# The first linear layer of the third adjacency product in three rounded passes, in a four-layer graph network

**Profiler page.** One profiled execution on the slowest core, in us unless ns is written; L12 is line 12 of the kernel. 1 busy time (PEld: TensorE's weight loads), 2 busy tenths in 40 slices (PEclk: granted clock), 3 DMA queues, 4 the chain that ended last, 5 costly groups with the idle time before them and its releaser, 6 DMA issues.

```text
span 1740.8 us, 19567 instructions
## 1 busy us (share of the span) xinstructions
PE 1729.7 (99%) x7800; PEld 1408.3 (81%) x7800; DVE 1172.1 (67%) x1221; ACT 993.7 (57%) x1271; POOL 0.2 (0%) x4
## 2 busy tenths in 40 slices
PE   9999999999999999999999999999999999999998
PEld 4477888888888888888888888888888888888887
DVE  6988796856555446555465547554497667899996
ACT  1476775344466457756564446554464446667775
POOL 0000000000000000000000000000000000000000
PEclk9999999999999999999999999999999999999999
DMA  9998986455655556455555646464656657999994
GB/s 377 421 385 330 374 331 245 166 187 200 219 219 194 190 195 257 159 198 215 197 185 207 222 172 264 168 215 175 227 209 219 223 210 293 371 362 353 381 384 174
DMA packets 66538, 438.40 MB, mean 252 GB/s; under 512 B 7056, under 2 KB 11280, under 8 KB 14224
## 3 DMA queue, kind: packets, MB, share of 16 engines
q1 hardware_dynamic: 62336, 434.93, 66.4%
q10 hardware_dynamic: 4112, 2.23, 0.4%
HBM read 435.03 MB, written 2.10 MB: 251 GB/s over the span
## 4 chain that ended last, share of the span: by engine, by line
PE 95%; DVE 2%; DMA 1%; ACT 1%; issue 0%; SPq 0%; DVEq 0%; ACTq 0%
PE ps_main L1212 18%; PE ps_main L1214 18%; PE ps_main L1213 18%; PE ps_part L1214 10%; PE ps_part L1212 10%; PE ps_part L1213 10%; PE ps_rows L1256 4%; PE ps_main L1246 3%; PE ps_h L1250 1%; PE ps_h L1251 1%; PE ps_h L1252 1%; DVE acc L946 1%; DMA first_t<-in_first 1%; PE ps_h L1212 0%; PE ps_h L1214 0%
## 5 line engine op out<-in xcount | busy, mean ns | idle before, releaser
L1202 DVE TENSOR_TENSOR pool<-land,pool 128x2048 fp32r<-128x2048 f32 x362 | 825.8, 2289 | 410.8 <-ACT pool L804 280.2
L804 ACT CAST pool<-land 128x2048 fp32r<-128x2048 f32 x298 | 568.0, 1912 | 345.0 <-PE ps_part L1214 195.7
L1212 PE MATMUL ps_main<-pool,x_hi 128*128 128x512 f32 x1412 | 556.0, 394 | 0.6 <-DVE pool L1202 0.5
L1214 PE MATMUL ps_main<-pool,x_lo 128*128 128x512 f32 x1412 | 549.7, 389 | 0.0
L1213 PE MATMUL ps_main<-pool,x_hi 128*128 128x512 f32 x1412 | 549.6, 389 | 0.0
L1212 PEld LDWEIGHTS ps_main<-pool,x_hi 128*128 128x128 f32 x1412 | 265.3, 188 | 55.5 <-issue 1.2
L1214 PEld LDWEIGHTS ps_main<-pool,x_lo 128*128 128x128 f32 x1412 | 265.1, 188 | 55.5
L1213 PEld LDWEIGHTS ps_main<-pool,x_hi 128*128 128x128 f32 x1412 | 265.3, 188 | 54.1 <-issue 1.0
L1212 PE MATMUL ps_part<-pool,x_hi 128*128 128x512 f32 x760 | 300.0, 395 | 0.0
L1214 PE MATMUL ps_part<-pool,x_lo 128*128 128x512 f32 x760 | 295.9, 389 | 0.0
L1213 PE MATMUL ps_part<-pool,x_hi 128*128 128x512 f32 x760 | 295.8, 389 | 0.0
(11 more groups left out here) (143 smaller groups left out, 927.6 us busy)
## 6 DMA issues: line engine op xcount, KB each, us to landing
land<-in_at SPq DMA_DIRECT2D x320, 1024.0 KB, 4.9
land<-in_a SPq DMA_DIRECT2D x64, 1024.0 KB, 5.6
land<-in_a_rows SPq DMA_DIRECT2D x24, 1024.0 KB, 8.6
x_res<-in_x SPq DMA_DIRECT2D x7, 256.0 KB, 12.1
out<-h ACTq DMA_DIRECT2D x7, 256.0 KB, 5.5
land<-in_at SPq DMA_DIRECT2D x4, 256.0 KB, 5.7
land<-in_at SPq DMA_DIRECT2D x2, 512.0 KB, 7.7
agg<-in_xt SPq DMA_DIRECT2D x4, 256.0 KB, 13.7
```

Of the source, the lines that this page charges most:

```text
L804: nc.scalar.copy(pool[:, HI[v], :], loaded(v)).then_inc(act_groups, 1)
L1202: nc.vector.tensor_tensor(pool[:, RAW[v], :], loaded(v), pool[:, HI[v], :].bitcast(F32), ALU.subtract).then_inc(lo_done, 1)
L1212: nc.tensor.matmul(bank[:, :], tile(hi, jt), block_hi, start=t.first and j == 0, stop=False)
L1214: return nc.tensor.matmul(bank[:, :], tile(lo, jt), block_hi, start=False, stop=t.final and j == GJ - 1)
```

**Starting point.**

- median of three runs: 1742.97 us
- the profiled execution: 1742.68 us
- its span: 1740.8 us
- TensorE busy: 1729.7 us (99%)
- VectorE busy: 1172.1 us (67%)
- ScalarE busy: 993.7 us (57%)
- DMA: 438.40 MB, mean 252 GB/s
- chain that ended last: TensorE 95%, VectorE 2%, DMA 1%, ScalarE 1%

**Computes.**

```python
x = _layernorm(x + _L0_gnn_ref(...))        # product 0: scaled adj @ x, then W, relu
x = _layernorm(x + _L1_gnn_ref(...))        # product 1: adj @ h / deg, W_self, W_neigh
# third layer: products 2 to 6
def _mlp(x, W1, b1, W2, b2, W3, b3):
    a = jax.nn.leaky_relu
    x = a(x @ W1 + b1, NEG_SLOPE)
    x = a(x @ W2 + b2, NEG_SLOPE)
    return a(x @ W3 + b3, NEG_SLOPE)
u, v = (u_node_feats, v_node_feats)
for _ in range(NUM_ROUNDS):                 # 3 rounds; the last u isn't needed
    v = _mlp(uv_adj_mat @ u, uv_W1, uv_b1, uv_W2, uv_b2, uv_W3, uv_b3)
    u = _mlp(vu_adj_mat @ v, vu_W1, vu_b1, vu_W2, vu_b2, vu_W3, vu_b3)
# fourth layer: products 7 and 8
X_in = _message(X, A, W_in)
X_out = _message(X, A.T, W_out)
```

**Patch.** In the third product, `agg` gets a high part (ScalarE, step `agg_hi`, into `h1_hi`) and a low part (VectorE, step `agg_lo`, into `h1_lo`), and the first layer takes three rounded passes over them. The weight `uv_W1` is split too, with the other layers' weights, in the middle of the second product; its parts lie in the first tables' memory, which is free by then. The planner's chain has the two steps more, `lin1` has a cost of 690 in place of 860, and `agg_hi` may start only when the second layer of the chunk before is done.

```diff
-    MLP_IN: [("DVE", "agg", 690), ("PE", "lin1", 860), ("ACT", "act1", 1420), ("DVE", "low1", 690), ("PE", "lin2", 690),
+    MLP_IN: [("DVE", "agg", 690), ("ACT", "agg_hi", 620), ("DVE", "agg_lo", 690), ("PE", "lin1", 690), ("ACT", "act1", 1420), ("DVE", "low1", 690), ("PE", "lin2", 690),
...
-        until = {"lin1": "act2", "act1": "lin2", "act2": "rows" if kind == MLP_NORM else "lin3"}.get(name)
+        until = {"agg_hi": "lin2", "lin1": "act2", "act1": "lin2", "act2": "rows" if kind == MLP_NORM else "lin3"}.get(name)
...
+        w_lo |= {"uv_W1": tile_of(first_r, 1), "uv_W3": sb("w_lo_uv_W3", [P, P], F32R)[:, :]}
+        w_hi = {name: sb("w_hi_" + name, [P, P], F32R)[:, :] for name in LAYERS if name != "uv_W1"}
+        w_hi["uv_W1"] = tile_of(first_r, 0)
...
+                if step == "agg_hi":
+                    act.wait_ge(agg_done, e + 1)
+                    if n:
+                        act.wait_ge(lin2_done, n)
+                    nc.scalar.copy(h1_hi[:, :], agg[:, :]).then_inc(agg_high, 1)
...
+                if step == "agg_lo":
+                    dve.wait_ge(agg_high, count(MLP_KINDS, e) + 1)
+                    nc.vector.tensor_tensor(h1_lo[:, :], agg[:, :], h1_hi[:, :].bitcast(F32),
+                                            ALU.subtract).then_inc(agg_low, 1)
...
                 if step == "lin1":
-                    pe.wait_ge(agg_done, e + 1)
+                    if n == 0:
+                        pe.wait_ge(weights_split, 1)
+                    pe.wait_ge(agg_low, n + 1)
                     if n:
                         pe.wait_ge(h2_ready, n)
-                    nc.tensor.matmul(ps_h2[:, :], w[tag(p) + "_W1"], agg[:, :], start=True, stop=True).then_inc(lin1_done, 1)
+                    layer(ps_h2, tag(p) + "_W1", h1_hi, h1_lo).then_inc(lin1_done, 1)
                 if step == "lin2":
-                    if n == 0:
-                        pe.wait_ge(weights_split, 1)
...
-LAYERS = ("uv_W2", "uv_W3", "vu_W2", "vu_W3")
-KEPT = "uv_W3"
+LAYERS = ("uv_W1", "uv_W2", "uv_W3", "vu_W2", "vu_W3")
```

More of the change, by code:

```diff
@@ L620, in adj_resnorm @@
         w_lo = {name: tile_of(later_r, i) for i, name in enumerate(LAYERS)}
-        w_lo[KEPT] = sb("w_lo_" + KEPT, [P, P], F32R)[:, :]
-        w_hi = {name: sb("w_hi_" + name, [P, P], F32R) for name in LAYERS}
+        w_lo |= {"uv_W1": tile_of(first_r, 1), "uv_W3": sb("w_lo_uv_W3", [P, P], F32R)[:, :]}
+        w_hi = {name: sb("w_hi_" + name, [P, P], F32R)[:, :] for name in LAYERS if name != "uv_W1"}
+        w_hi["uv_W1"] = tile_of(first_r, 0)
         ident, bias3_t = w["ident"], w["b3"]
@@ L661, in adj_resnorm @@
         weights_split = sem("weights_split")
+        agg_high = sem("agg_high")
+        agg_low = sem("agg_low")
         h1_low = sem("h1_low")
@@ L1158, in split_weights @@
                 for name in LAYERS:
-                    last = nc.vector.tensor_copy(w_hi[name][:, :], w[name])
+                    last = nc.vector.tensor_copy(w_hi[name], w[name])
                 last.then_inc(weights_hi, 1)
@@ L1162, in split_weights @@
                 for name in LAYERS:
-                    last = nc.vector.tensor_tensor(w_lo[name], w[name], w_hi[name][:, :].bitcast(F32), ALU.subtract)
+                    last = nc.vector.tensor_tensor(w_lo[name], w[name], w_hi[name].bitcast(F32), ALU.subtract)
                 last.then_inc(weights_split, 1)
@@ L1249, in layer @@
             def layer(ps, name, hi, lo):
-                nc.tensor.matmul(ps[:, :], w_hi[name][:, :], hi[:, :], start=True, stop=False)
+                nc.tensor.matmul(ps[:, :], w_hi[name], hi[:, :], start=True, stop=False)
                 nc.tensor.matmul(ps[:, :], w_lo[name], hi[:, :], start=False, stop=False)
-                return nc.tensor.matmul(ps[:, :], w_hi[name][:, :], lo[:, :], start=False, stop=True)
+                return nc.tensor.matmul(ps[:, :], w_hi[name], lo[:, :], start=False, stop=True)
             def by_rows(ps, lhs, weight):
```

**After the run.** New time over old: 1.0025, so close to no change.

The median of 13 runs is 1747.05 us (1745.26 to 1749.62), against 1742.6 us for the kernel before (13 runs, 1742.11 to 1743.85). The ratio is 1.0025, 95% interval 1.0017 to 1.0033: 4.45 us slower. The runs of the changed kernel spread over 4.36 us, those of before over 1.74 us.

What follows compares the result with a forecast made beforehand. The prediction took TensorE to bound the kernel: 1742.97 us less 1.2 us saved by the passes, with the added ScalarE and VectorE work covered, gave about 1741.8 us, range 1738.9 to 1744.2 us.

Steps and rivals of the forecast that it cites:

- TensorE bounds this part, and its queue sets the end: From 460 to 1700 us TensorE is busy 1239.04 of 1240 us, so the end moves by what its queue gains or loses.
- The three rounded passes save 0.15 us a chunk: Third product's first layer: three passes of 0.71 us together replace an fp32 matmul of 0.86 us in each of eight chunks.
- I expect it to stay covered: Third product: 1.27 us a chunk of added ScalarE and VectorE work, 10.2 us together, stays hidden behind TensorE's other turns.
- It can move the end by a microsecond or two either way: All later work: the planner lays it out anew from slightly shifted times, moving the end by a microsecond or two.
- The 1.2 us of gain: TensorE in the third product: 8 x 0.15 = 1.2 us saved over the eight chunks, all on the path.
- The strongest way to a slower kernel: Third-to-fourth product change: ScalarE nearly full, TensorE waits 1.27 us in each of eight chunks, 1752 us; slower by over 0.2%: 0.07.

**Why the prediction was wrong.**

The forecast was no change: 1741.8 us, in a range up to 1744.2 us. The time is 1747.05 us, against 1742.6 us before.

- **TensorE bounds this part, and its queue sets the end.** Right. In the kernel before it was busy for 1239.04 of the 1240 us from 460 to 1700 us, and in the changed one a delay of 4.7 us that arose at the handover was still 4.70 us at 1544 us.

- **The three rounded passes save 0.15 us a chunk against the one fp32 matmul.** Right. 0.69 us of TensorE's time stand where 0.86 us stood, 8 x 0.17 = 1.4 us in all, if every chunk saves what these two readings show.

- **"I expect it to stay covered": the chain's added 1.27 us are hidden behind other blocks' work.** This step failed, and it failed for one chunk: a term that the sum put at nothing measured 2.63 us of waiting. The claim was taken from an average: both engines had gaps, and TensorE had never run out of other turns in the third product. But at the end of the product it does run out, since the fourth product needs the last chunk's result. In the kernel before, that result (`x_lo`, the low part of the fourth product's input) was complete at 686.81 us and TensorE's first pass on it ran at 687.56 us: 0.75 us to spare, less than the 1.1 us by which the change lengthens the chain (1.27 us of added steps less the 0.17 us saved).

  And the chain grew by more than that. It begins 0.43 us late and ends 3.43 us late (`x_lo` starts at 689.55 us instead of 686.12 us). Of the 3.0 us between, 1.1 us are the added steps themselves; the rest comes from queueing. Each engine takes its work in the order that the planner laid down. A block's split stands in it as one piece of about 2.3 us on VectorE and 2.5 us on ScalarE, and a small step that has just missed its place waits for such a piece: the activation behind the first layer had gone ahead of a split before, at 667.59 us, and now went behind it, at 671.04 us. The third layer's passes waited in TensorE's own order too, 3.1 us behind their input instead of 1.8 us.

  TensorE then idled for 2.63 us, once. With the last chunk alone put back to the old form, the kernel took 1743.36 us. With all eight in the new form and a planner that kept VectorE free ahead of one step of the last chunk, it took 1742.95 us, and the wait was gone. With the last chunk alone in the new form it took 1747.37 us, of which a delay of 1.79 us was there before that chunk and 2.67 us came at the handover. So neither the arithmetic nor the amount of added work is the main cause of the loss, but the late end of one chunk's chain at the handover, set by the order of the work on the engines.

- **"It can move the end by a microsecond or two either way": the planner's new order.** Too small. The range had no room for a hole in TensorE's queue, though the chain's deadline could be read from the kernel: the first turns of the next product. The planner's own model even had the hole. Worked out from the two kernel files, its times put the end of the last chunk's `x_lo` at 684.3 us before and at 689.4 us after the change, and leave TensorE without work at this place for 0.6 us and for 4.5 us.

- **The clock was left out of the sum.** TensorE idled for 2.63 us up to 690.38 us and ran two passes at the full speed. Then its granted clock fell from 2.4 to 1.2 GHz (0.50 of full in the stretch from 692 to 694 us), and passes took 0.43 instead of 0.23 us until it rose again at about 694.5 us. With ten unused passes put into the hole, the low part came just as late, the clock stayed full, and the kernel took 1745.78 us: the clock costs 1.27 us of the 4.45, by the medians. The Trainium skill, page "TensorE: Matmul & The Clock Gate", section "Wait — 56ns, not 53.3ns?", states 426.7 ns from start to start for a matmul of 512 columns at 1.2 GHz; the trace agrees, with its 0.43 us.

- **The 1.2 us of gain.** It was paid back early. Two small waits of 0.7 us each, at about 511 and 524 us, where the chunks' chains stand close together (the first steps of these chains start 8 to 10 us apart, later ones 30 to 40 us), idle TensorE for 1.41 us that it did not idle before. That is as much as the passes save, and would explain why even the version without the late handover (1742.95 us) is not faster than the kernel before beside it (1742.61 us). No run takes these waits away alone, so this is argued and not shown; two such waits, 1.08 us together, also appear when the first seven chunks keep the old form under a new order.

- **The strongest way to a slower kernel** was given as a wait of 1.27 us in each of the eight chunks, 1752 us. The sign of this risk was right, its form wrong: with seven chunks in the new form and the last in the old one the ratio to the kernel before is 1.0003 (interval 0.9994 to 1.0013), so most of the loss hangs on the last chunk.

The account by medians, from 1742.6 us: passes saved and small waits added, +0.3 us (the kernel with the better order, 1742.95 us); the wait at the handover, +2.8 us (the kernel with the filled hole, 1745.78 us); the low clock, +1.3 us (1747.05 us).

**What to carry to other kernels.**

A chain that is hidden behind other work has no cost until its deadline; find the chunk that has a deadline (the last of a stage, whose result the next stage needs), read from the trace before how much time it has to spare there (here 0.75 us), and hold the added steps against that, not against the mean. On engines that work in order, added steps of 0.6 and 0.7 us can cost a chain a whole block piece of 2 to 3 us, since they change which pieces stand in front of the next steps; so look at the planner's or queue's order at that place before counting idle time. And where TensorE gets a new hole in the middle of a kernel, allow for the clock in the price: here a hole of 2.63 us could cost it, while holes of 0.7 us left it full.

**What the runs showed that was not expected.**

The clock's fall is a matter of the run. One kernel had the same hole of 2.6 us as the changed one and in its profiled execution kept the full clock, while the changed kernel's execution lost about 1.6 us to it. The runs one by one agree. Of the 13 runs of the changed kernel, the eight with a mean granted clock of 0.998 over the span took 1746.96 to 1749.62 us, the five with 0.999 took 1745.26 to 1746.35 us. The kernel with the last chunk alone in the new form has the same two groups, three runs at 0.998 (1748.31 to 1749.15 us) and four at 0.999 (1746.67 to 1747.37 us). With the hole filled all ten are at 0.999 or 1.000 and lie within 1.07 us, from 1745.22 us, about the fastest run of the changed kernel. So most of the spread of 4.36 us goes with the clock. Where in the span the clock fell is known for the profiled executions alone, and what decides whether it falls stays open. Also, ten passes of work that nobody uses made a kernel faster: 1745.78 against 1747.05 us.
